# A kernel of an adaptive-norm layer with local attention: the spread of the inverse deviations without a diagonal, and a new order of the loops of four engines

### What is the reference?

```python
h = layernorm(x) * (1 + ca) + sa
x = x + ga * quaternion_memory(h, ...)            # a first block, once
h = layernorm(x) * (1 + cb) + sb
x = x + gb * ffn(h, ...)
# ffn: six layers, DIM 128, 16 heads of 64, window 32
for i in range(6):
    x = attn_layer(shift_tokens(x), Wqkv[i], q_scale[i], k_scale[i], Wo[i]) + x
    x = ffn_layer(shift_tokens(x), ln_g[i], ln_b[i], W1[i], b1[i], W2[i], b2[i]) + x
# attn_layer: q, k, v = x @ Wqkv; l2norm of q and k; scaled rotary; softmax over a
#   window of 64 keys with mask; out @ Wo
# ffn_layer: xn = (x - mu) / sqrt(var + 1e-05) * g + bln; a, gate = split(xn @ W1 + b1)
#   a * gelu(gate) @ W2 + b2
```

### What does the change do?

The step that builds the diagonal goes. The spread's weights are now the column `frs`, read with step zero along the free dimension, and its moving operand is the identity. The four loops get new bodies: the same steps, in another order, some for another tile number, and with other first iterations. The diff, without the line that drops the semaphore `f_diag`:

```diff
@@ -440,11 +440,6 @@
 
                 pool.wait_ge(f_dev, g + 1)
                 pool.tensor_tensor(frs[:, :], fvar[:, :], exponent[:, :], ALU.pow).then_inc(f_inv, 1)
-
-            def ffn_diagonal(g):
-
-                pool.wait_ge(f_inv, g + 1)
-                pool.tensor_scalar(fdiag[:, :], ident, frs[:, :], None, ALU.mult).then_inc(f_diag, 1)
 
             pool_links = [0]
 
@@ -485,31 +480,30 @@
                     L, j = SPLIT_STEP[g]
                     tables(L, j + 1, 1)
 
-            for g in range(-6, G):
-                if live(g + 1):
-                    add_halves(g + 1, 0, 1)
+            for g in range(-15, G):
+                if live(g + 1):
                     add_halves(g + 1, 1, 0)
-                    side_scale(g + 1)
-                if live(g + 2):
-                    table_tile(g + 2)
+                if live(g + 15):
+                    side_tables(g + 15)
+                if live(g + 4):
+                    weights(g + 4)
+                if live(g + 2):
+                    side_add(g + 2, 1)
                 if live(g + 1):
                     add_halves(g + 1, 1, 1)
                     unit(g + 1, 0)
                     unit(g + 1, 1)
-                if live(g + 5):
-                    weights(g + 5)
                 if live(g + 2):
                     add_halves(g + 2, 0, 0)
-                if live(g + 6):
-                    side_tables(g + 6)
-                if live(g + 2):
+                    side_scale(g + 2)
                     fold_squares(g + 2)
+                    add_halves(g + 2, 0, 1)
+                if live(g + 4):
+                    table_tile(g + 4)
                 if live(g):
                     ffn_inv_deviation(g)
-                    ffn_diagonal(g)
-                if live(g + 2):
-                    side_add(g + 2, 0)
-                    side_add(g + 2, 1)
+                if live(g + 3):
+                    side_add(g + 3, 0)
 
         @block.scalar
         def _(act):
@@ -682,7 +676,31 @@
                     weights_high(*SPLIT_STEP[g])
 
             act.wait_ge(in_prm, 16)
-            for g in range(-6, G):
+            for g in range(-5, G):
+                if live(g + 1):
+                    evac_q(g + 1, 0)
+                    evac_q(g + 1, 1)
+                if live(g + 2):
+                    square(g + 2, 2)
+                if live(g + 1):
+                    evac_k(g + 1, 0, 0)
+                    side_evac_k(g + 1)
+                if live(g + 3):
+                    side_evac_v(g + 3)
+                if live(g + 1):
+                    evac_k(g + 1, 0, 1)
+                if live(g + 2):
+                    square(g + 2, 3)
+                if live(g + 1):
+                    evac_k(g + 1, 1, 0)
+                    evac_k(g + 1, 1, 1)
+                if live(g + 5):
+                    weights(g + 5)
+                if live(g):
+                    ffn_square(g)
+                    ffn_scale(g)
+                if live(g + 2):
+                    evac_v(g + 2, 0)
                 if live(g + 1):
                     probabilities(g + 1)
                 if live(g):
@@ -692,45 +710,26 @@
                 if live(g):
                     ffn_gelu(g, 0)
                     ffn_gelu(g, 1)
+                if live(g + 2):
+                    evac_v(g + 2, 1)
+                if live(g):
                     ffn_gelu(g, 2)
                 if live(g + 1):
                     evac_p(g + 1, 1)
+                if live(g + 2):
+                    carry_k(g + 2)
                 if live(g):
                     load_table(ACT.Exp, g)
-                if live(g + 6):
-                    weights(g + 6)
-                if live(g + 4):
-                    side_square(g + 4)
-                    side_evac_v(g + 4)
                 if live(g + 1):
                     evac_o(g + 1, 0)
                 if live(g + 3):
                     square(g + 3, 0)
                 if live(g + 1):
                     evac_o(g + 1, 1)
+                if live(g + 4):
+                    side_square(g + 4)
                 if live(g + 3):
                     square(g + 3, 1)
-                if live(g + 2):
-                    carry_k(g + 2)
-                    side_evac_k(g + 2)
-                    evac_q(g + 2, 0)
-                    evac_q(g + 2, 1)
-                if live(g + 3):
-                    square(g + 3, 2)
-                if live(g + 2):
-                    evac_k(g + 2, 0, 0)
-                    evac_k(g + 2, 0, 1)
-                if live(g + 3):
-                    square(g + 3, 3)
-                if live(g + 2):
-                    evac_k(g + 2, 1, 0)
-                    evac_k(g + 2, 1, 1)
-                if live(g + 1):
-                    ffn_square(g + 1)
-                    ffn_scale(g + 1)
-                if live(g + 3):
-                    evac_v(g + 3, 0)
-                    evac_v(g + 3, 1)
 
         @block.tensor
         def _(pe):
@@ -1049,8 +1048,8 @@
 
             def ffn_spread(g):
 
-                pe.wait_ge(f_diag, g + 1)
-                pe.matmul(ps[:, SPREAD_BANK, BC_COL:BC_COL + P], one, fdiag[:, :], start=True, stop=True).then_inc(f_bc, 1)
+                pe.wait_ge(f_inv, g + 1)
+                pe.matmul(ps[:, SPREAD_BANK, BC_COL:BC_COL + P], frs[:, :].broadcast_to([P, P]), ident, start=True, stop=True).then_inc(f_bc, 1)
 
             def ffn_gates(g, b):
                 L = TILES[g][0]
@@ -1097,59 +1096,60 @@
 
             pe.wait_ge(masks_ready, 3)
             pe.wait_ge(cleared, 6)
-            for g in range(-4, G):
+            for g in range(-3, G):
+                if live(g + 1):
+                    mask_scores(g + 1)
+                if live(g):
+                    values(g, 1)
+                if live(g + 3):
+                    side_project(g + 3)
+                if live(g):
+                    transpose_o(g, 0)
+                if live(g + 2):
+                    project(g + 2, 0)
+                if live(g):
+                    transpose_o(g, 1)
+                if live(g + 2):
+                    project(g + 2, 1)
+                if live(g + 1):
+                    transpose_q(g + 1, 0)
+                    transpose_q(g + 1, 1)
+                    side_transpose(g + 1)
                 if live(g + 2):
                     project(g + 2, 2)
+                if live(g + 1):
+                    transpose_k(g + 1, 0)
+                if live(g + 2):
+                    project(g + 2, 3)
                 if live(g):
                     project_o(g, 0)
                 if live(g + 1):
-                    transpose_k(g + 1, 0)
+                    transpose_k(g + 1, 1)
                 if live(g):
                     project_o(g, 1)
-                if live(g + 2):
-                    project(g + 2, 3)
-                if live(g + 1):
-                    transpose_k(g + 1, 1)
-                if live(g):
-                    ffn_centre(g)
                 if live(g + 1):
                     scores(g + 1, 0)
                     scores(g + 1, 1)
                 if live(g):
+                    ffn_centre(g)
+                if live(g + 2):
+                    project(g + 2, 4)
+                if live(g):
                     ffn_variance(g)
                 if live(g + 2):
-                    project(g + 2, 4)
                     project(g + 2, 5)
                 if live(g):
                     ffn_spread(g)
+                if live(g + 1):
+                    transpose_p(g + 1, 0)
+                if live(g):
                     ffn_gates(g, 1)
-                if live(g + 1):
-                    transpose_p(g + 1, 0)
-                if live(g):
                     ffn_gates(g, 0)
                 if live(g + 1):
+                    values(g + 1, 0)
                     transpose_p(g + 1, 1)
-                    values(g + 1, 0)
-                if live(g + 2):
-                    mask_scores(g + 2)
                 if live(g):
                     ffn_out(g)
-                if live(g + 1):
-                    values(g + 1, 1)
-                if live(g + 4):
-                    side_project(g + 4)
-                if live(g + 1):
-                    transpose_o(g + 1, 0)
-                if live(g + 3):
-                    project(g + 3, 0)
-                if live(g + 1):
-                    transpose_o(g + 1, 1)
-                if live(g + 3):
-                    project(g + 3, 1)
-                if live(g + 2):
-                    side_transpose(g + 2)
-                    transpose_q(g + 2, 0)
-                    transpose_q(g + 2, 1)
             for j in range(OUT_TILES):
                 back(j)
 
@@ -1508,38 +1508,40 @@
                 v.tensor_tensor(yout[:, j, :], yout[:, j, :], x1[:, t, :], ALU.add).then_inc(y_ready, 1)
 
             for g in range(-3, G + 1):
-                if live(g):
+                if live(g - 1):
+                    add_x(g - 1)
+                if live(g):
```

(70 more changed lines are left out.)

### Where does the old version spend its time?

One profiled execution on the slowest core, in us unless ns is written; L12 is line 12 of the kernel. 1 busy time (PEld: TensorE's weight loads), 2 busy tenths in 40 slices (PEclk: granted clock), 3 DMA queues, 4 the chain that ended last, 5 costly groups with the idle time before them and its releaser, 6 DMA issues.

```text
span 465.9 us, 11602 instructions; the slowest of 8 cores (461.3 to 465.9 us)
## 1 busy us (share of the span) xinstructions
PE 403.9 (87%) x4378; PEld 323.4 (69%) x4397; DVE 341.4 (73%) x788; ACT 315.4 (68%) x574; POOL 313.5 (67%) x240
## 2 busy tenths in 40 slices
PE   2769469998989989899998999989999899998784
PEld 2545248876867868678786787867878577786673
DVE  4797866758787777878878788787887778778332
ACT  2642024568777878778787787877878678777652
POOL 7268329766869887697876978769787577756301
PEclk9876656889999999999999999999999999999987
DMA  6951804141515436353462544635436143241400
GB/s 177 250 197 45 254 1 128 55 91 47 138 59 145 117 103 155 120 136 106 122 176 102 135 110 120 146 131 135 120 109 171 59 91 113 71 94 46 91 1 17
DMA packets 24518, 52.27 MB, mean 112 GB/s; under 512 B 2800, under 2 KB 7408, under 8 KB 24464
## 3 DMA queue, kind: packets, MB, share of 16 engines
q1 hardware_dynamic: 24464, 51.53, 40.2%
HBM read 41.10 MB, written 10.42 MB: 111 GB/s over the span
## 4 chain that ended last, share of the span: by engine, by line
PE 52%; DVE 22%; issue 10%; POOL 7%; ACT 6%; DMA 1%; SPq 0%; POOLq 0%; DVEq 0%; ACTq 0%
PE ps L893 14%; PE ps L923 10%; PE ps L1035 7%; PE ps L971 6%; PE ps L1013 4%; DVE ss L1374 4%; PE ps L1089 2%; POOL frs L442 2%; POOL fdiag L447 2%; DVE fg L1486 2%; ACT kT L624 2%; ACT sq L597 2%; PE ps L1053 2%; DMA tr<-in_x 1%; DVE mx L1417 1%
## 5 line engine op out<-in xcount | busy, mean ns | idle before, releaser
L1369 DVE TENSOR_TENSOR tr<-ps,tabl 128x1024 f32<-128x1024 f32 x76 | 91.7, 1224 | 49.8 <-ACT sq L597 49.7
L437 POOL TENSOR_TENSOR u<-u,rn 128x1024 f32<-128x1024 f32 x38 | 71.6, 1906 | 57.3 <-DVE rn L1176 57.3
L424 POOL TENSOR_TENSOR u<-tr 128x512 f32<-128x512 f32 x76 | 96.0, 1276 | 8.9 <-DVE tr L1369 8.9
L893 PE MATMUL ps<-whi,xs 128*128 128x512 f32 x228 | 74.3, 408 | 0.7 <-issue 0.7
L597 ACT ACTIVATE sq<-ps 128x512 f32<-128x512 f32 x76 | 45.6, 600 | 24.6 <-PE ps L893 23.6
L893 PE MATMUL ps<-wlo,xs 128*128 128x512 f32 x114 | 55.1, 483 | 2.5 <-DVE xs L1356 1.8
L430 POOL TENSOR_TENSOR sq<-sq 128x1024 f32<-128x1024 f32 x19 | 45.1, 2373 | 14.4 <-ACT sq L597 14.4
L624 ACT ACTIVATE kT<-ps 64x512 f32<-64x512 f32 x76 | 44.8, 589 | 9.0 <-PE ps L923 7.9
L893 PEld LDWEIGHTS ps<-whi,xs 128*128 128x128 f32 x228 | 45.1, 198 | 7.4 <-issue 0.9
L647 ACT ACT_TABLE_LOAD x38 | 48.8, 1283 | 0.7
L602 ACT ACTIVATE vs<-ps 128x512 f32<-128x512 f32 x38 | 22.7, 598 | 36.0 <-PE ps L893 34.3
(11 more groups left out here) (200 smaller groups left out, 792.1 us busy)
## 6 DMA issues: line engine op xcount, KB each, us to landing
vf<-v_scratch SPq DMA_DIRECT2D x76, 256.0 KB, 5.4
v_scratch<-vs SPq DMA_DIRECT2D x19, 512.0 KB, 2.6
wraw<-in_wqkv SPq DMA_DIRECT2D x18, 512.0 KB, 7.6
wo<-in_wo SPq DMA_DIRECT2D x6, 512.0 KB, 8.8
w<-in_w SPq DMA_DIRECT2D x6, 341.0 KB, 9.0
w<-in_w SPq DMA_DIRECT2D x6, 192.0 KB, 8.9
od<-in_w SPq DMA_DIRECT2D x3, 341.0 KB, 5.0
tr<-in_x SPq DMA_DIRECT2D x3, 256.0 KB, 7.8
```

Of the source, the lines that this page charges most:

```text
L424: pool.tensor_tensor(uh[:, j, :, :, lo], th[:, j, :, 0, :, lo], th[:, j, :, 1, :, hi], ALU.add).then_inc(added, 1)
L437: pool.tensor_tensor(x, x, rn[:, g % 2, j * H:j * H + H].unsqueeze(2).broadcast_to([P, H, DH]), ALU.mult).then_inc((q_normed, k_normed)[j], 1)
L893: mm = pe.matmul(ps[:, (QK_BANK + V_BANK)[c], :], xs[:, g % 2, x, :], w[TILES[g][0] % 2][:, cols], start=(i == 0), stop=(i == 2))
L1369: v.tensor_tensor(tr[:, c, :, :].rearrange("p s (h d) -> p s h d", d=DH), q, cs, ALU.mult).then_inc(rotated, 1)
```

### How fast was the old version?

| | before |
|---|---|
| median of 3 runs | 470.19 us |
| profiled execution, its own time | 467.66 us |
| its span, slowest core | 465.9 us |
| granted clock, mean of a core | 0.932 to 0.943 |
| PE busy | 403.9 us (87%) |
| DVE busy | 341.4 us (73%) |
| ACT busy | 315.4 us (68%) |
| POOL busy | 313.5 us (67%) |

### What happened to the run time?

Run time went down by 3.2%.

The kernel after takes 454.72 us (median of 4 runs, 454.0 to 455.98) against 470.16 us before: ratio 0.9684, 95% interval 0.9646 to 0.9721. That is 15.4 us less by the medians (14.9 by the ratio), where 11 were forecast.

What follows compares the result with a forecast made beforehand. TensorE was taken to set the pace, so only its idle 1.13 us a tile could be won. Waits of 0.38, 0.16 and 0.11 give 0.65 us, times 17 is 11 us: 470.2 - 11 = 459 us, range 449 to 471.

Steps and rivals of the forecast that it cites:

- Only TensorE's idle time can be won: In the 19 tile iterations TensorE sets the pace; only its idle 1.13 us a tile can be won, 0.65 expected.
- The diagonal's wait shrinks little: TensorE's 0.42 us wait at the spread: variance now read behind the row maxima's subtraction, so only 0.11 us won.
- The wait for the normalised tile goes: TensorE's wait before the probabilities' first transposes: these now follow the spread, winning 0.38 us a tile.
- The gated product's wait goes: TensorE's wait for the gated product: square sums (1.13 us) now fill VectorE's wait for the spread, winning 0.16 us.
- The ends: Whole kernel: the gain was counted over 17 full iterations only, 0.65 us a tile giving 11 us.
- The way to the slower side: Before the spread: variance behind subtraction loses 0.6 us a tile, longer lead-in; about 476 us; chance slower by over 1% 0.14.

### Why the forecast time came near, though one of its steps was wrong

The main cause of the 15.4 us is that TensorE waits less in each of the 19 tiles: the interval, the mean time from one tile's spread product to the next one's, is 18.66 us instead of 19.46. The larger part comes from taking the diagonal out of the chain variance, power, diagonal, spread. Alone, with the old loops, this brought 10.5 us (ratio 0.9782). The new loops alone, with the diagonal, brought nothing clear of noise in the whole time (0.9982, 95% interval 0.9956 to 1.0007) and 0.19 us a tile in the interval; on top of the removal they bring the rest, 0.40 us a tile. The two need each other, since 0.40 + 0.19 us a tile for each alone is less than 0.80 for both.

- **Only TensorE's idle time can be won: held in the main.** The forecast put it at 1.13 us a tile and expected 0.65 of it; 0.80 came, as a mean over the cores. On the slowest core the idle time fell by 0.69 us a tile and the interval by 0.87, so a part was won from time that the profile lists as busy (the scores, below). The Trainium skill, Perfetto Trace Analysis, section Optimization Strategy, says to look for the gaps on the engine that matters and for what each of them waits on. That is what worked here: the largest wait led to an operation on GpSimd, which was busy for only 63.70 of 80 us.
- **"The diagonal's wait shrinks little", worth 0.11 us, the order worth the other 0.54: this step failed.** The wait did not shrink by 0.11 us but grew, from 0.42 to 0.47. That it would stay was foreseen, and for the right reason: in the kernel after a tile's variance is ready at 260.16 us and VectorE reads it at 260.59, when the subtraction of the row maxima, 1.22 us long, is about over. But the small change of the wait was taken for the worth of the removal, and that was wrong. With the diagonal put back into the new order, TensorE waits 1.20 us at the spread and the kernel takes 467.7 us. So removing it is worth 0.61 us a tile there, and 0.40 in the old order.
- **It was the latency, not the work.** When GpSimd builds the diagonal and nobody reads it, the kernel takes 455.7 us and the interval is 18.68 us. The operation's own row said 0.61 us, and 0.61 us is what the interval grows by in the new order once the spread waits for it. The Trainium skill, Perfetto Trace Analysis, section GPSIMD Engine Instruction, advises timing GpSimd by the spacing of starts, not by reported spans. Here the two are close: in the kernel before, the diagonal is listed with 0.61 us and the next addition starts 0.58 us behind it (266.24 and 266.82); the power is listed with 0.57 us and the diagonal, which waits for it, starts 0.66 us behind it (265.58).
- **The wait for the normalised tile goes (0.38 us), as the first transposes of the probabilities now follow the spread: held.** With these transposes put back behind the first half of the gate products it returned with 0.39 us, and the kernel took 465.2 us.
- **The gated product's wait goes (0.16 us), as the square sums fill VectorE's wait: it went, but the reason is only half shown.** With the square sums put back behind the normalisation TensorE waited 1.02 us a tile for the gated product, and the kernel took 473.1 us, more than before the change. So the new order needs them where they are. But in the old order, where they stand behind the normalisation, taking out the diagonal alone already removed this wait. Also, the profile of the kernel before lists it on two of the eight cores only. The stretch around it, from the first half of the values to the output product, is 1.65 us on a core with it (270.18 to 271.83) and on one without (267.51 to 269.16); with only the diagonal out it is 1.45 us (264.33 to 265.78), so the wait was real on both.
- **A term was missing: the scores (queries times keys).** In the old order the second half of the scores waited inside its block for ScalarE's copy of the keys; that wait stood in the profile with the weight loads only (0.34 us a tile), and the forecast added up the waits of the products. The block is 0.32 us shorter after. With the output projection put back ahead of the last keys the block was 2.38 us instead of 1.88 long and the kernel took 464.3 us. The sum with measured terms is 0.38 + 0.16 + 0.32 - 0.05 = 0.81 us a tile. The terms are read on one core, where the interval fell by 0.87 us; the mean of all cores is 0.80, so the agreement is good to some 0.1 us and not better. That the forecast was off by only 4 us is partly luck: its waits were wrong by 0.16 us a tile in one direction, and the missing 0.32 acted in the other.
- **The ends.** The forecast took 17 intervals and no change outside them. The lead-in grew by 1.2 us, the first interval, the last tiles and the end together shrank by 1.9.
- **The way to the slower side**, the variance behind the subtraction costing more than was won, came in kind and not in size: the variance does wait for the subtraction, but the wait grew by 0.05 us only. Whether reading the variance ahead of the subtraction would be better in the new order was not tried, nor which of the four loops makes the lead-in longer, nor the moved weight split of GpSimd by itself.

### What carries over to other kernels?

Price a removed operation by the chain that it stands in, not by how the wait behind it changes in the final kernel: a new order can refill that wait, and then the removal and the order are worth more together than apart. Here moving steps alone mostly gathered a full engine's short waits in one place (1.20 us at the spread instead of 1.28 in four places), and only the shorter chain in front of that place turned them into time. In loops this tight the position of one step decides more than its length suggests, so each swap is worth a run of its own: three single swaps cost 10 to 18 us each here. These prices are no shares of the gain: together the swaps lengthen the interval by 2.08 us, while the new loops bring 0.40 us on top of the removal.

### What did the runs show that was not expected?

A new break in TensorE's stream cost more than its listed wait. The transposes put back gave a wait of 0.39 us and 0.54 us of interval; the output projection put back gave 0.29 us and 0.48. The starts show where a good part of this lies. In the kernel after, eight products of the output projection are listed with 1.06 us, and the next product starts 0.90 us behind their first (254.38 and 255.28), so it starts 0.16 us before they are listed as done. A product that waits starts behind the listed end of the one before, and this overlap is lost on top of the wait. The twenty products ahead of the scores take as long in both orders: 2.31 us (239.06 to 241.37) with the projection moved, 2.32 us (254.38 to 256.70) in the kernel after. The whole excess lies in the scores, 2.38 us instead of 1.88. Where the place had hardly any overlap to lose, the excess was small: with the square sums moved, the wait of 1.02 us for the gated product stood where 0.05 us had overlapped (265.49 and 264.91 + 0.63), and the interval grew by 1.06. It is no rule for a wait that only grows: the diagonal put back lengthened the wait by 0.73 us and the interval by 0.61. No run tested this reading by itself.

A column read with step zero as weights cost no more than a full matrix did. Behind its wait the spread is listed with 0.49 us in both kernels, and its weight loads with a median of 187 and 188 ns.
